# Group normalization and five Newton-Schulz steps on 1024 matrices: another form of the quartic, another order and another placement of evictions

## The edit

The quartic is written as a product of two shifted copies of P (`P_T` on `p_t`, `P_N` on `p_n`), so that what is left to add to the product is a plain multiple of A or W, which VectorE takes while it evicts; `h1` and `h2` and their operations on ScalarE and GpSimd go. `p_n` and `p2_n` get the difference of the shifts on their way: from the bank by VectorE, or on the diagonal squares by GpSimd. The last product is scaled into `y2_t` by ScalarE, and GpSimd adds it to x (in the last step VectorE does both as before). Each batch of TensorE takes the next of eight banks in turn and waits for the eviction of the batch eight places ahead. `a_n` and `w_n` are doubled. Step 0's statistics go in three chains (batch 0, batch 1, batches 2 and 3), and the orders of steps 0 and 1 on all engines are mixed batch by batch. TensorE transposes A in step 0, P and W in steps 0 and 1, and P2 in steps 0, 1 and the last one (before: A and P in steps 0 and 1, W in step 0, P2 in steps 0 and 1). ScalarE makes all of A but batches 0 and 2 of step 0. The out scale's chain is separated from that of A's scale, and loads are issued in the order of steps 0, 3, 1, 4, 2.

```diff
-P1, P0 = -4.5, 3.375
-H1, H0 = -8.625, 24.609375
-H_EYE = H0 - H1 * P1
+P1 = -4.5
+H1 = -8.625
+P_SUM, P_PRODUCT = 6.75, 36.0 - H1 * P1
+P_T = (P_SUM + (P_SUM * P_SUM - 4.0 * P_PRODUCT) ** 0.5) / 2.0
+P_N = P_SUM - P_T
...
-LOW = (0, 1, 2, 3)
-HIGH = (4, 5, 6, 4)
-HIGH_MOVED = (5, 6, 4, 5)
-STATS_BANK = 7
+def turns(last, first_chains):
...
+    for i in range(2, last):
+        order += [("ww", i, b) for b in every]
+        order += [("pp1", i + 1, b) for b in every]
+        order += [("y2t", i + 1, b) for b in every]
+        if i + 3 <= last:
+            order.append(("mean", i + 2 + first_chains, 0))
+        order += [("w2", i + 1, b) for b in every]
+        if i + 2 <= last:
+            order += [("aa", i + 2, b) for b in every[0:2]]
+        if i + 3 <= last:
+            order.append(("sq", i + 2 + first_chains, 0))
+        if i + 2 <= last:
+            order += [("aa", i + 2, b) for b in every[2:4]]
+        order += [("pp2", i, b) for b in every]
+        order += [("v", i, b) for b in every]
+        order += [("y4", i, b) for b in every]
+        order += [("w4", i, b) for b in every]
+        order += [("y5", i, b) for b in every]
+    order += [
+        ("ww", 7, 0), ("ww", 7, 1), ("ww", 7, 2), ("p2n", 7, 0), ("p2n", 7, 1), ("ww", 7, 3), ("p2n", 7, 2), ("pp2", 7, 0),
+        ("p2n", 7, 3), ("pp2", 7, 1), ("pp2", 7, 2), ("pp2", 7, 3), ("v", 7, 0), ("v", 7, 1), ("v", 7, 2), ("v", 7, 3),
...
-        h1 = sb("h1", matrices)
...
-        h2 = sb("h2", matrices)
...
+        FIRST_PARTS = [range(0, 1), range(1, 2), range(2, 4)]
...
+        BY_PE = dict(a={0}, p={0, 1}, w={0, 1}, p2={0, 1, last})
...
+        DVE_MAKES = {0: (0, 2)}
...
+        def out_by_dve(s):
+            return s == last
...
+        def bank_of(kind, s, b=0):
+            return bank[place[kind, s, b] % BANKS]
...
-            def h_plus_eye(s, tile, scaled, ready):
-                for b in range(BATCHES):
-                    pool.wait_ge(scaled, batch_done(s, b))
-                    add_eye(tile, b, eye_h).then_inc(ready, 1)
...
+            def diagonal(dst, i):
+                rows = slice(i * SQUARE, (i + 1) * SQUARE)
+                eyes = eye_pd[rows, rows].unsqueeze(1).broadcast_to([SQUARE, STEP_MATS, SQUARE])
+                return nc.gpsimd.tensor_tensor(dst[rows, i], blocks_p[rows, i], eyes, ALU.add)
...
+            def x_plus_y5(s, b):
+                pool.wait_ge(y5_ready, done(s, b))
+                nc.gpsimd.tensor_tensor(x_sb[:, s % SLOTS, bs(b)], x_sb[:, s % SLOTS, bs(b)], y2_t[s % 2][:, bs(b)],
+                                        ALU.add).then_inc(out_ready, 1)
...
+            for i in range(2, last):
+                for b in every:
+                    x_plus_y5(i - 1, b)
+                pool.wait_ge(out_ready, done(i - 1, 3))
+                for k in range(SQUARES):
+                    p2_square(i, k)
+                pool.wait_ge(p2_diagonal, square_done("p2", i, 3))
+                for b in every:
+                    w_plus_p1(i + 1, b)
...
+            def y5_scaled(s, b):
+                act.wait_ge(y5_ps, done(s, b))
+                act.wait_ge(*small_out_at(chain_of(s, b), OUT_SCALE_MADE))
+                for i, m in enumerate(mm(b)):
+                    ins = nc.scalar.activation(y2_t[s % 2][:, m], bank_of("y5", s, b)[:, i], ACT.Copy,
+                                               scale=out_scale[:, s % SLOTS, m:m + 1])
+                ins.then_inc(y5_ready, 1)
...
+            def pn_from_banks(s, b):
+                dve.wait_ge(pn_ps, pe_transposes_of("p", s, b))
+                if s >= 1:
+                    dve.wait_ge(pp1_ps, done(s - 1, b))
+                eyes = of_banks(on_batch(eye_pd))
+                nc.vector.tensor_tensor(batch_by_squares(p_n, b), of_banks(bank_of("pn", s, b)[:]), eyes, ALU.add).then_inc(pn_ready, 1)
...
+                nc.vector.scalar_tensor_tensor(zq_n[:, bs(b)], a_n[s % 2][:, bs(b)], H1, bank_of("pp1", s, b)[:],
+                                               ALU.mult, ALU.add).then_inc(z_ready, 1)
...
+            def claim(kind, s, b=0):
+                n = place[kind, s, b]
+                if n >= BANKS:
+                    pe.wait_ge(*evicted(*TURNS[n - BANKS]))
+                return bank[n % BANKS]
...
+            def y4(s, b):
+                into = claim("y4", s, b)
+                pe.wait_ge(q_ready, done(s, b))
+                products(into, b, lambda m: zq_n[:, m], lambda m: y2_t[s % 2][:, m], y4_ps)
...
+            keep_warm(16)
             mean_product(0)
+            keep_warm(5)
+            mean_product(1)
+            keep_warm(5)
             sq_product(0)
+            keep_warm(8)
             sq_product(1)
...
+            at(0, 0)
             sq_product(2)
+            aa(0, 0)
+            at(0, 1)
+            pn(0, 0)
+            aa(0, 1)
+            pp1(0, 0)
```

More of the change, by code:

```diff
@@ L256, in bs @@
+        TURNS = turns(last, first_chains)
+        place = {turn: n for n, turn in enumerate(TURNS)}
+        assert len(place) == len(TURNS)
+        def bank_of(kind, s, b=0):
+            return bank[place[kind, s, b] % BANKS]
         def bs(b):
@@ new lines, in _ @@
+            every = range(BATCHES)
+            load(0)
+            load(3)
+            load(1)
+            load(4)
+            load(2)
+            move_a(1)
+            move_a(2)
+            move_p(2)
+            move_a(3)
+            for b in every:
+                store(0, b)
+            reload(5)
+            move_w(2)
+            move_p(3)
+            move_a(4)
+            for i in range(2, last):
+                for b in every:
+                    store(i - 1, b)
+                move_p2(i)
+                if i + 4 <= last:
+                    reload(i + 4)
+                move_w(i + 1)
@@ L333, in _ @@
+            for b in every:
+                store(last, b)
             for slot in range(SLOTS):
@@ L391, in _ @@
+            for b in every:
+                x_plus_y5(last - 1, b)
         @block.scalar
         def _(act):
[L393 to L403 removed]
+            act.wait_ge(consts_ready, 1)
@@ new lines, in _ @@
+            y2t_copy(0, 2)
+            wt_copy(0, 1)
+            make_a(1, 0)
+            w_copy(0, 2)
+            make_a(1, 1)
+            y2t_copy(0, 3)
+            wt_copy(0, 2)
+            make_a(1, 2)
+            w_copy(0, 3)
+            make_a(1, 3)
+            wt_copy(0, 3)
+            a_square(1, 0)
+            y4_copy(0, 0)
+            a_square(1, 1)
+            y4_copy(0, 1)
+            for k in range(2, 4):
+                a_square(1, k)
+            v_copy(0, 0)
+            fourth_roots(3)
@@ new lines, in _ @@
+            roots(4)
+            y4_copy(0, 2)
+            v_copy(0, 1)
+            y4_copy(0, 3)
+            for b in every:
+                make_a(2, b)
+            for b in range(2, 4):
+                v_copy(0, b)
+            a_square(2, 0)
+            y2t_copy(1, 0)
+            for k in range(1, 4):
+                a_square(2, k)
+            w_copy(1, 0)
+            wt_copy(1, 0)
+            y2t_copy(1, 1)
+            fourth_roots(4)
+            y2t_copy(1, 2)
+            roots(5)
@@ new lines, in out_from_banks @@
+                ins.then_inc(last_out_ready, 1)
+            every = range(BATCHES)
+            for g in range(2):
+                statistics(0, g)
+            means(0, 0)
+            statistics(0, 2)
+            for k in range(1, 3):
+                means(0, k)
+            statistics(0, 3)
+            means(0, 3)
+            means(1, 0)
+            means(0, 4)
+            statistics(0, 4)
+            means(0, 5)
+            means(1, 1)
+            statistics(0, 5)
+            for k in range(2, 4):
+                means(1, k)
@@ new lines, in _ @@
+            scales(0, 0)
+            means(1, 4)
+            scales(0, 1)
+            statistics(0, 6)
+            means(1, 5)
+            scales(0, 2)
+            statistics(0, 7)
+            scales(0, 3)
+            means(2, 0)
+            scales(0, 4)
+            scales(1, 0)
+            make_a(0, 0)
+            scales(1, 1)
+            means(2, 1)
+            scales(1, 2)
+            means(2, 2)
+            scales(1, 3)
+            means(2, 3)
+            scales(1, 4)
+            means(2, 4)
@@ new lines, in _ @@
+            out_scales(2, 3)
+            statistics(2, 0)
+            out_scales(0, 4)
+            p_from_banks(0, 2)
+            means(3, 1)
+            statistics(2, 1)
+            means(3, 2)
+            statistics(2, 2)
+            means(3, 3)
+            p_from_banks(0, 3)
+            means(3, 4)
+            z_from_banks(0, 1)
+            means(3, 5)
+            statistics(2, 3)
+            for b in range(2, 4):
+                pn_from_banks(0, b)
+            statistics(2, 4)
@@ new lines, in _ @@
+            scales(3, 0)
+            statistics(2, 5)
+            z_from_banks(0, 2)
+            scales(3, 1)
+            statistics(2, 6)
```

(239 more changed lines are left out.)

1671 lines of the change are left out of this document (810 added, 861 removed), and 20 rows, old and new, of the table order.

## The program it belongs to

```python
def setup_inputs(seed=0):
    x = 0.007807 + 0.1251 * jax.random.normal(key, (32, 32, 128, 128), jnp.float32)

def reference(x):
    return x + ref(gn(x))           # 1024 matrices of 128 x 128

def ref(A):                         # NUM_ITER = 5
    normA = jnp.sqrt(jnp.sum(A2 * A2, axis=(1, 2)))
    Y = A2 / normA[:, None, None]
    Z = I
    for _ in range(NUM_ITER):
        T = 0.5 * (3.0 * I - jnp.matmul(Z, Y))
        Y = jnp.matmul(Y, T)
        Z = jnp.matmul(T, Z)
    return Y * jnp.sqrt(normA)[:, None, None]

def gn(v, G=16, eps=1e-5):          # 32 channels: two matrices in a group
    return (v - mean) / jnp.sqrt(var + eps)
```

## The kernel as it stood

| what | value |
| --- | --- |
| time, median of 3 runs | 370.17 us (369.79 to 370.18) |
| profiled execution: span, slowest core | 356.7 us (cores: 352.4 to 356.7) |
| mean granted clock, core 0 and core 5 | 0.975 and 0.998 |
| PE / DVE / ACT / POOL busy | 322.2 / 289.5 / 227.4 / 154.0 us |
| POOL, `h` plus unit matrix, 64 of 128x512 | 80.2 us, 1285 ns each |
| DVE, output from bank, 128 of 128x128 | 34.3 us, 340 ns each |
| DVE, making A, 52 of 128x128 | 14.0 us |
| ACT, making A, 76 of 128x128 | 31.3 us |
| ACT, `h` multiples of A and W, 64 of 128x512 | 17.9 + 17.5 us |

### One profiled run, no edit

How to read it: one execution, slowest core, us unless ns; L and a number is a source line. 1 busy time by engine, 2 the same in 40 slices (tenths; PEclk the granted TensorE clock), 3 DMA queues, 4 the chain that set the end, 5 groups by cost and what they waited for, 6 DMA issues and landing times.

```text
span 356.7 us, 9268 instructions; the slowest of 8 cores (352.4 to 356.7 us)
## 1 busy us (share of the span) xinstructions
PE 322.2 (90%) x2738; PEld 316.0 (89%) x2738; DVE 289.5 (81%) x762; ACT 227.4 (64%) x435; POOL 154.0 (43%) x128
## 2 busy tenths in 40 slices
PE   0689989999999999799998999989989999799993
PEld 0579979999998999689988999889989999799993
DVE  4698889988998999788979899799938398969334
ACT  0176946898475994939687795959597807716220
POOL 0044475557356537280906464281908610504000
PEclk9999999999999999999999999999999999988886
DMA  6900000133516456733783366433383351102405
GB/s 178 268 27 1 3 0 2 40 77 96 148 45 168 104 141 160 168 81 88 195 181 76 82 169 154 115 84 81 86 184 76 96 128 30 32 2 65 84 0 119
DMA packets 46128, 34.16 MB, mean 96 GB/s; under 512 B 5120, under 2 KB 37888, under 8 KB 46080
## 3 DMA queue, kind: packets, MB, share of 16 engines
q1 hardware_dynamic: 46080, 33.57, 38.4%
HBM read 8.39 MB, written 8.39 MB: 47 GB/s over the span
## 4 chain that ended last, share of the span: by engine, by line
PE 52%; DVE 13%; SPq 12%; issue 12%; ACT 5%; DMA 3%; DVEq 0%; ACTq 0%
PE bank L1054 49%; SPq L287 10%; PE bank L1049 3%; DVE x_sb L841 3%; DMA x_sb<-x 2%; SPq L332 1%; ACT w_n L427 1%; ACT p_n L467 1%; ACT y_t L419 1%; DVE w_t L806 1%; DVE blocks_p L745 1%; DMA p_n<-blocks_p 1%; SPq L282 1%; DVE p_t L811 1%; DVE p_t L823 1%
## 5 line engine op out<-in xcount | busy, mean ns | idle before, releaser
L345 POOL TENSOR_TENSOR h<-h,eye_h 128x512 f32<-128x512 f32 x64 | 80.2, 1285 | 65.7 <-ACT h L444 59.5
L345 POOL TENSOR_TENSOR w_n<-w_n,eye_p 128x512 f32<-128x512 f32 x30 | 38.6, 1316 | 65.5 <-DVE blocks_w L745 65.5
L1054 PE MATMUL bank<-p_n,p_t 128*128 128x128 f32 x512 | 61.9, 278 | 3.0 <-DMA p_n<-blocks_p 2.5
L1054 PEld LDWEIGHTS bank<-p_n,p_t 128*128 128x128 f32 x512 | 59.6, 194 | 3.6 <-issue 3.4
L345 POOL TENSOR_TENSOR a_n<-a_n,eye_p 128x512 f32<-128x512 f32 x28 | 35.0, 1279 | 44.2 <-PE bank L1049 27.2
L834 DVE SCALAR_TENSOR_TENSOR p_t<-bank,eye 128x512 f32<-128x512 f32 x32 | 21.6, 682 | 19.4 <-PE bank L1054 19.0
L419 ACT ACTIVATE y_t<-bank 128x512 f32<-128x512 f32 x32 | 18.4, 592 | 27.8 <-PE bank L1054 27.5
L841 DVE SCALAR_TENSOR_TENSOR x_sb<-bank,out_scale,x_sb 128x128 f32<-128x128 f32 x128 | 34.3, 340 | 1.1 <-PE bank L1054 0.9
L1054 PE MATMUL bank<-zq_n,y_t 128*128 128x128 f32 x256 | 31.3, 277 | 3.2 <-ACT w_n L427 2.8
L1054 PE MATMUL bank<-a_t,a_n 128*128 128x128 f32 x256 | 31.9, 278 | 2.3 <-DVE p_t L811 1.0
L1054 PE MATMUL bank<-w_t,w_n 128*128 128x128 f32 x256 | 31.7, 284 | 2.4 <-DVE w_t L806 2.4
(11 more groups left out here) (75 smaller groups left out, 592.1 us busy)
## 6 DMA issues: line engine op xcount, KB each, us to landing
x_sb<-x SPq DMA_DIRECT2D x32, 256.0 KB, 5.4
out<-x_sb SPq DMA_DIRECT2D x32, 256.0 KB, 3.9
p_n<-blocks_p SPq DMA_DIRECT2D x112, 64.0 KB, 2.0
w_t<-blocks_w SPq DMA_DIRECT2D x76, 64.0 KB, 2.0
a_t<-blocks_a SPq DMA_DIRECT2D x68, 64.0 KB, 2.0
```

Of the source, the lines that this page charges most:

```text
L345: return nc.gpsimd.tensor_tensor(tile[:, bs(b)], tile[:, bs(b)], on_batch(eye_multiple), ALU.add)
L1054: ins = nc.tensor.matmul(bank[banks[b]][:, i], lhs_t(m), rhs(m), start=True, stop=True)
```

## Expected

The prediction took TensorE to bound the kernel and summed 370.2 - 12 (middle steps) - 6 (start) - 4 (end wait and clock) + 2 (transposes) = 350 us, range 340 to 361, with chance 0.92 of faster by over 0.2%.

## Timing with the edit

Faster: a run takes 3.0% less time than it did.

The changed kernel took 358.87 us (358.79 to 359.4) beside 370.12 us of the kernel before: ratio 0.970, 95% interval 0.9685 to 0.9712. Measured again beside the kernel before in a later run, it took 338.79 us beside 355.68 us: ratio 0.951, interval 0.946 to 0.9565. The two measurements differ in TensorE's clock. In the first, the cores of the changed kernel had a mean granted clock of 0.90 to 0.93; in the later one 0.97 to 1.00. The later runs ran in four jobs, each on another chip; which chip the first measurement ran on isn't on record, so a difference between chips isn't ruled out. Three single executions of later kernels, in which some cores had a clock of 0.82 to 0.87, took 379 to 391 us and are left out of the times.

The account below looks back on a forecast made before the run.

Parts of the forecast that it names:

- Waits in the middle steps: Six middle steps: eight banks in turn and no scaled tiles by ScalarE and GpSimd save 2 of 3.4 us each, 12 us.
- The start: Steps 0 and 1: A's chain begins some 4 us earlier batch by batch, finer order may fill 2 us: 6 us.
- The wait near the end: Near the end TensorE idles 2.4 us; transposing by TensorE in the last step takes that wait away, 2 us.
- the last step's transposes: Transposes by TensorE go from 112 to 128, a cost of about 2 us.
- The clock: Near the end TensorE's clock falls to 0.83 and 0.81; 2 us of that loss taken as saved.
- The rival, ScalarE late with Y2 and W: In-order ScalarE delivers late after output evictions: 3 us more in six steps, first gain lost, about 378 us; slower 0.07.
- The prediction's 31 us of work in 36: Each step: ScalarE gets 16 scaled evictions and nearly all of A's making, about 31 us of work in 36.

## Looking back

### Why the prediction was right in direction, and which terms it mis-sized

**The main cause.** The change leaves TensorE's ten products per step as they are and takes out the time in which it waits. At a full clock the mean of the cores gains 3.5 us by the y5 products of step 1, 11.1 us from there to those of step 5, and some 2 us behind. A middle step with statistics went from 39.6 us to 36.4 or 37.4 us, where ten groups of products need 35.7 us. The time went from 355.68 to 338.79 us (ratio 0.951) at a clock of 0.97 to 1.00, and from 370.12 to 358.87 us (0.970) where the changed kernel was given 0.90 to 0.93.

**Waits in the middle steps, forecast at 12 us.** The prediction counted 2 us of 3.4 in each of six steps. The runs show 11.1 us over four steps (1.6 to 4.1 us each). The size held. The reasons held only in part. The prediction named two: eight PSUM banks in turn, and the shift tiles of ScalarE and GpSimd. Eight banks weren't needed: with six in turn the changed kernel took 338.89 us beside 338.79. The reason that the runs bear out is VectorE's work and order. With the output put back on VectorE, behind its other work, the changed kernel's four middle steps took 156.4 us instead of 147.1, with TensorE waiting 1.90 us in a step for Z. But this relief is worth little by itself: with three quarters of the output work left out, the kernel before lost only 2.5 us (352.99 beside 355.51), because TensorE still waited for W, which ScalarE evicts between copies of squares, and for the sums of squares. With those two waits ordered away alone it took 357.45 beside 356.04 us, because TensorE then waited 2.16 us for the means. With both it fell to 351.87 us, and a middle step to 38.7 us, with 1.66 us still waited for the means. The changed kernel does both, and has the means ready a step ahead; that last point wasn't tried alone. Neither were the shift tiles. The run with 38.7 us a step still had them and the fixed banks, so in it they cost together at most the 1.3 to 2.3 us left to the changed kernel, and the wait for the means accounts for about as much.

**The start, forecast at 6 us: this term was mis-sized.** It took 4 us for statistics batch by batch and 2 us for the finer order of steps 0 and 1. Measured are 3.5 us by step 1 in the mean of the cores (4.9 us on one pair). With the first statistics held until all four loads were in, the y5 products of step 1 came 5.1 us later and the time went from 338.79 to 343.93 us. So the batches gave the 4 us and a little more, but the rest of the new start cost 1.6 us where 2 us were forecast as gain. The clock is part of it: from 10 to 20 us the kernel before had 1.00 on all cores, the changed kernel 0.50 to 0.53 on four and 0.83 on one. The cores with 1.00 came to step 1 at 122.1 to 122.4 us, the others at 123.0 to 124.8.

**The wait near the end, forecast at 2 us.** At a full clock the part behind the y5 products of step 5 gained 1.8 to 2.1 us, with the last step's transposes already paid. This held.

**The clock, forecast as 2 us given back: this is the step that failed.** The prediction took the 0.83 and 0.81 near the end of the kernel before as a local loss, of which part would be saved. Without this term its sum is a gain of 18 us (12 + 6 + 2 - 2), and at a full clock 16.9 us were measured. In the first measurement only 11.3 us were. There the changed kernel had 0.87 over the middle steps (core 5) and made 322 matmul instructions in 40 us, fewer than the 330 of the kernel before at 1.00 with its waits. Against the later runs the kernel before took 14.4 us more and the changed kernel 20.1 us more. So the worse conditions of the first measurement took 5.6 us more from the changed kernel, where 2 us were to be given back. That the changed kernel lost its gain in the middle steps to the clock is shown by its own rows: at 0.87 to 0.90 such a step took 40.1 us in the mean of the cores. For the kernel before a lower clock is argued and not shown: its timed executions took 370 us where its profiled one spans 356.7 us, while in later runs the time lies 1.5 to 2.2 us above the longest span. A lower clock in the timed executions would fit, but the record has no clocks of them. That the total of 350 us came within 9 us of the 358.87 us, with a base of 370 us that later runs put at 355 to 356, is in part luck: the later time of 338.79 us lies below its range of 340 to 361.

**Is the lower clock a price of the change?** Not of the change alone. The same kernel ran its middle steps at 0.87 to 0.90 in one measurement and at 1.00 in another, busy all the time in both. What made the difference, the chip or its state, stays open. And 18 waits put into it, at a full clock, cost 24 us and gave nothing back (362.49 beside 338.79 us, in two jobs). The Trainium skill, "TensorE: Matmul & The Clock Gate", "Seeing it yourself", tells of a peak-current limiter that takes a whole die to 13/16 of 2.4 GHz under dense matmuls. The traces agree with the value: the windows at the end of the kernel before show 0.83 and 0.81. They don't agree with the whole die: from 310 to 350 us of that execution cores 0 and 1 had 0.84, core 2 0.96 and core 3, of the same die, 1.00. That page also has it hold as long as the load lasts; the later runs differ from it, with all eight cores dense and 1.00 over the middle steps, and the measurement decides.

**The rival, ScalarE late with Y2 and W.** Put at about 378 us (by the terms of the sum it would be 380), it did not come about: with the output's 112 scaled evictions of 389 ns, ScalarE was busy for 207 us, less than the 227 us of the kernel before, because the shift tiles and part of the squares left it. The prediction's 31 us of work in 36 was too much: it was 30.0 us in 40, or 27 us per step, and TensorE waited for none of it in the middle steps.

### What to carry to other kernels

Ask of a tuned kernel not which engine is busiest but what each engine must deliver next: a wait taken away in one place comes back as a wait for the next late thing in an in-order queue, and here only the change that moved the work and the order together got all of it. Statistics and other side work that TensorE needs are worth trying a whole step ahead. Read the granted clock of the profile beside the time, and compare kernels only within one job: here the same pair stood at 370 and 359 us, and at 356 and 339 us.

### What the runs showed of the hardware

The clock of a fully busy TensorE differed between measurements of one kernel, 0.87 and 1.00 over the same stretch of work, with ratios to the kernel before of 0.970 and 0.951. Where it was lowered it changed back and forth while TensorE stayed busy: on core 5 of the first measurement it was 0.81 from 110 to 124 us, 1.00 from 126 to 128, 0.81 from 130 to 144, 1.00 from 146 to 150 and 0.81 from 152 to 166.

Small operations of VectorE took several times longer while GpSimd added tiles. In the kernel before, the 128x32 operation on the squares of the deviations took 0.19 us with GpSimd idle and 1.02 us while GpSimd worked from 189.96 to 194.92 us:

```profile
74.68 0.19 DVE L654 SCALAR_TENSOR_TENSOR dev_sq<-dev 128x32 f32<-128x32 f32 x1
...
190.25 1.02 DVE L654 SCALAR_TENSOR_TENSOR dev_sq<-dev 128x32 f32<-128x32 f32 x1
```

```profile
189.96 4.96 POOL L345 TENSOR_TENSOR w_n<-w_n,eye_p 128x512 f32<-128x512 f32 x4 [11.33 <-DVE blocks_w L745]
```

The Trainium skill, "GPSIMD Engine Reference", "1. Specifications", says that GpSimd's SBUF interfaces are shared with VectorE and that instructions of VectorE with two SBUF inputs contend for them. This operation reads `dev` twice, and the trace agrees, with 1.02 us.
